# Two graph layers: a new order of operations within the turns of TensorE, ScalarE, GpSimd and the loads

### Which function is being tuned?

```python
# layer 0: hyperbolic attention (row sums _sqnorm, Moebius addition, log and exp maps)
att = jax.nn.sigmoid(left[:, :, None] + right[:, None, :] + att_b) * adj
x_local = logmap(x[:, :, None, :], x[:, None, :, :], C)
support_t = jnp.einsum('bij,bijd->bid', att, x_local)
x = _layernorm(x + expmap(x, support_t, C))
# layer 1: a message of each pair (i, j), summed over the edges
h = jax.nn.relu(hi[:, :, None, :] + hj[:, None, :, :] + b1)
y = jnp.einsum('bijk,kl->bijl', h, W2) + b2
y = _layernorm(y) * gamma + beta
out = jnp.einsum('bij,bijh->bih', adj, y)
x = _layernorm(x + out)
```

### What does the change do?

No operation and no wait is added or removed. The `body` of the loads gets a lag, so that in turn t it loads both forms of adjacency of group t-1 and the features of group t. The bodies of GpSimd, ScalarE and TensorE call the same steps in a new order, and some with another lag: TensorE does `spread_rows`, `gram` and `spread_logits` for a instead of b, `row_ranks(.., 0)` for b instead of c, and the tiles up to `gather(.., 3)` for c instead of d; GpSimd does `h_part` for c and `keep_x2` for b; ScalarE does `l0_esig`, `l0_lnd`, `l0_lse` and `l0_logs` for a, `distance(.., 1)` for b, `inv_std(.., 1)` and `squares(.., 2)` for c, and `finish` for e. VectorE's body is unchanged.

```diff
--- before.py
+++ after.py
@@ -308,13 +308,14 @@
                     sp.wait_ge(sem["rk"], g)
                     sp.dma_start(adjt[:, :], grp(adj_t, g)).then_inc(sem["adjt_loaded"], 16)
 
-            def body(a):
-                if a is not None:
-                    load_adj(a)
+            def body(a, b):
+                if b is not None:
+                    load_adjt(b)
+                    load_adj(b)
+                if a is not None:
                     load_x(a)
-                    load_adjt(a)
-
-            run_groups(sp, body, 0)
+
+            run_groups(sp, body, 1)
 
             def dense():
 
@@ -495,13 +496,17 @@
                 tt(fin1[:, :], fin1[:, :], osb[:, :], ALU.add).then_inc(sem["fin3"], 1)
 
             def body(a, b, c, d):
-                if b is not None:
+                if c is not None:
+                    h_part(c)
+                if b is not None:
+                    keep_x2(b)
                     hold(b)
                     weights_1(b)
                     weights_2(b)
+                if a is not None:
+                    cols_1(a)
+                if b is not None:
                     weights_3(b)
-                if a is not None:
-                    cols_1(a)
                 if d is not None:
                     finish_1(d)
                 if b is not None:
@@ -519,9 +524,6 @@
                     rows_2(b)
                     rows_3(b)
                     rows_4(b)
-                    h_part(b)
-                if a is not None:
-                    keep_x2(a)
 
             run_groups(pool, body, 3)
 
@@ -739,94 +741,97 @@
                 act.dma_start(grp(out, g), fo[:, :]).then_inc(sem["stored"], 16)
 
             def body(a, b, c, d, e):
-                if b is not None:
-                    l0_esig(b)
-                    l0_lnd(b)
-                if c is not None:
-                    distance(c, 1)
-                if d is not None:
-                    inv_std(d, 1)
-                if b is not None:
-                    l0_logs(b)
-                if d is not None:
-                    squares(d, 2)
+                if d is not None:
+                    relu(d, 3)
                     keep_y(d, 2)
-                    relu(d, 3)
-                if b is not None:
-                    l0_lse(b)
+                    inv_std(d, 2)
                 if a is not None:
                     l0_sqx(a)
-                if d is not None:
-                    inv_std(d, 2)
                 if b is not None:
                     l0_u(b)
                 if d is not None:
                     squares(d, 3)
+                if c is not None:
+                    l0_rs(c)
+                if d is not None:
                     keep_y(d, 3)
-                if c is not None:
-                    l0_rs(c)
-                if d is not None:
                     relu(d, 4)
+                if e is not None:
+                    finish(e)
                 if c is not None:
                     distance(c, 2)
                 if b is not None:
                     l0_w0(b)
+                if d is not None:
+                    inv_std(d, 3)
+                if b is not None:
                     l0_at(b)
+                if d is not None:
+                    keep_y(d, 4)
+                if c is not None:
+                    l0_x1t(c)
+                if b is not None:
                     l0_at2(b)
-                if c is not None:
-                    l0_x1t(c)
-                if d is not None:
-                    inv_std(d, 3)
+                if d is not None:
                     squares(d, 4)
-                    keep_y(d, 4)
                 if c is not None:
                     split0(c, 0)
+                if d is not None:
+                    inv_std(d, 4)
+                if a is not None:
+                    l0_norm(a)
+                if c is not None:
                     split0(c, 1)
-                if a is not None:
-                    l0_norm(a)
-                if d is not None:
-                    inv_std(d, 4)
-                if c is not None:
                     split1(c, 0)
                     split1(c, 1)
                 if a is not None:
                     l0_atanh(a)
+                if c is not None:
+                    split2(c, 0)
+                    split2(c, 1)
                 if e is not None:
                     store(e)
                 if c is not None:
-                    split2(c, 0)
-                    split2(c, 1)
+                    keep_x1(c)
                     distance(c, 3)
+                    relu(c, 0)
                     distance(c, 4)
-                    relu(c, 0)
                 if b is not None:
                     l0_m(b)
                     l0_sqm(b)
                 if c is not None:
                     squares(c, 0)
+                    keep_y(c, 0)
                 if a is not None:
                     l0_rows(a)
                 if c is not None:
-                    keep_y(c, 0)
+                    inv_std(c, 0)
                 if b is not None:
                     distance(b, 0)
                 if c is not None:
                     relu(c, 1)
-                    inv_std(c, 0)
+                if b is not None:
+                    l0_un(b)
                 if a is not None:
                     l0_bc(a)
-                if c is not None:
-                    keep_x1(c)
-                if b is not None:
-                    l0_un(b)
-                if d is not None:
-                    finish(d)
                 if b is not None:
                     l0_ez(b)
                 if c is not None:
+                    squares(c, 1)
                     keep_y(c, 1)
-                    squares(c, 1)
+                if a is not None:
+                    l0_esig(a)
+                    l0_lnd(a)
+                if c is not None:
                     relu(c, 2)
+                    inv_std(c, 1)
+                if a is not None:
+                    l0_lse(a)
+                    l0_logs(a)
+                if b is not None:
+                    distance(b, 1)
+                if c is not None:
+                    squares(c, 2)
 
             run_groups(act, body, 4)
             act.wait_ge(sem["stored"], 16 * groups)
@@ -1493,25 +1498,7 @@
                 last.then_inc(sem["e_ops"], 1)
 
             def body(a, b, c, d):
-                if b is not None:
-                    spread_rows(b)
-                if d is not None:
-                    turn_hot(d, 0)
-                if b is not None:
-                    gram(b)
-                if d is not None:
-                    second(d, 1)
-                    gather(d, 2)
-                if b is not None:
-                    spread_logits(b)
-                if d is not None:
-                    row_ranks(d, 4)
-                    turn_hot(d, 1)
-                if a is not None:
-                    logits_raw(a)
-                if d is not None:
-                    second(d, 2)
-                    gather(d, 3)
+                if d is not None:
                     add_rows(d, 1)
                     second(d, 3)
                     turn_hot(d, 2)
@@ -1522,8 +1509,9 @@
                     turn_x1(c)
                 if d is not None:
                     turn_hot(d, 3)
-                if c is not None:
-                    row_ranks(c, 0)
+                if a is not None:
+                    logits_raw(a)
+                if c is not None:
                     tables(c, 0)
                     tables(c, 1)
                 if d is not None:
@@ -1536,30 +1524,45 @@
                     rest1(c, 1)
                 if d is not None:
                     turn_hot(d, 4)
+                if a is not None:
+                    offsets(a)
                 if c is not None:
                     row_ranks(c, 1)
-                if a is not None:
-                    offsets(a)
-                    ranks_before(a)
-                if c is not None:
                     rest2(c, 0)
                     rest2(c, 1)
                 if d is not None:
                     add_rows(d, 4)
                 if c is not None:
+                    row_ranks(c, 2)
                     gather(c, 0)
                 if b is not None:
                     with_x_m(b)
-                if c is not None:
-                    row_ranks(c, 2)
-                if b is not None:
                     with_x(b)
+                if c is not None:
+                    second(c, 0)
                 if a is not None:
                     turn_rows(a)
-                if c is not None:
-                    second(c, 0)
+                    ranks_before(a)
+                if c is not None:
+                    gather(c, 1)
                     row_ranks(c, 3)
-                    gather(c, 1)
+                    turn_hot(c, 0)
+                if a is not None:
+                    spread_rows(a)
+                    gram(a)
```

(47 more changed lines are left out.)

### Where does the old version spend its time?

How to read it: one execution, slowest core, us unless ns; L and a number is a source line. 1 busy time by engine, 2 the same in 40 slices (tenths; PEclk the granted TensorE clock), 3 DMA queues, 4 the chain that set the end, 5 groups by cost and what they waited for, 6 DMA issues and landing times.

```text
span 570.8 us, 13394 instructions
## 1 busy us (share of the span) xinstructions
PE 500.5 (88%) x3556; PEld 362.3 (63%) x3604; DVE 468.2 (82%) x1563; ACT 442.6 (78%) x1525; POOL 308.8 (54%) x884
## 2 busy tenths in 40 slices
PE   2464999999999999999999999999999999998892
PEld 1353677676766767666766667675676766675661
DVE  3657697998899889997997999998988999966624
ACT  3534897978889787977879797977978797988661
POOL 2356456574565646574564657475564657553202
PEclk9999999998999989998999999998998999999998
DMA  6110200112120201112120111212020111000001
GB/s 163 51 60 28 75 20 26 52 38 76 38 75 28 85 20 38 57 38 75 38 76 20 57 38 39 75 38 76 28 86 18 39 56 40 20 19 20 20 20 38
DMA packets 15403, 27.17 MB, mean 48 GB/s; under 512 B 2096, under 2 KB 2864, under 8 KB 15328
## 3 DMA queue, kind: packets, MB, share of 16 engines
q1 hardware_dynamic: 10720, 17.91, 10.3%
q10 hardware_dynamic: 4608, 8.39, 3.9%
HBM read 17.91 MB, written 4.19 MB: 39 GB/s over the span
## 4 chain that ended last, share of the span: by engine, by line
PE 41%; ACT 19%; DVE 15%; issue 12%; DMA 8%; SPq 2%; POOL 1%; POOLq 0%; ACTq 0%; DVEq 0%
PE bank L1492 8%; DMA xts<-x_t 7%; PE bank L1480 6%; PE bank L1413 6%; ACT sq L719 4%; PE bank L1490 3%; PE bank L1464 3%; PE bank L1363 3%; PE bank L1463 3%; PE bank L1306 2%; DVE fbns L1149 2%; PE bank L1478 2%; DVE sj L1114 2%; ACT ht L701 2%; ACT w L624 2%
## 5 line engine op out<-in xcount | busy, mean ns | idle before, releaser
L719 ACT ACTIVATE sq<-bank 128x128 f32<-128x128 f32 x288 | 75.6, 277 | 24.1 <-PE bank L1480 23.3
L1464 PE MATMUL bank<-sj,tb 128*128 128x64 bf16 (+1 forms) x383 | 89.2, 295 | 1.8 <-issue 1.3
L1480 PE MATMUL bank<-w2c,ht 128*128 128x128 f32 x576 | 88.8, 297 | 0.0
L1463 PE MATMUL bank<-si,tb 128*128 128x64 bf16 (+1 forms) x368 | 82.6, 289 | 1.4 <-ACT tb L678 0.6
L1480 PEld LDWEIGHTS bank<-w2c,ht 128*128 128x128 f32 x576 | 73.0, 197 | 16.5 <-issue 14.6
L1492 PE MATMUL bank<-z,sit 128*128 128x128 f32 x512 | 74.1, 288 | 0.0
L1492 PEld LDWEIGHTS bank<-z,sit 128*128 128x128 f32 x512 | 61.9, 191 | 7.7
L692 ACT ACTIVATE absd<-ch,mid_all 128x512 f16<-128x512 f16 x64 | 46.6, 729 | 24.0 <-DVE si L1105 23.9
L1123 DVE TENSOR_TENSOR sit<-bank,rstd 128x512 f32<-128x512 bf16 (+1 forms) x80 | 50.4, 630 | 11.6 <-ACT rstd L729 8.0
L719 ACT ACTIVATION_READ_ACCUMULATOR sq<-bank 128x1 f32 x288 | 59.9, 208 | 0.0
L701 ACT ACTIVATE ht<-bank,b1c 128x512 f32<-128x512 f32 (+1 forms) x80 | 51.7, 646 | 4.6 <-PE bank L1464 4.6
(11 more groups left out here) (215 smaller groups left out, 1369.6 us busy)
## 6 DMA issues: line engine op xcount, KB each, us to landing
x_all<-x_n SPq DMA_DIRECT2D x16, 256.0 KB, 3.6
xts<-x_t SPq DMA_DIRECT2D x16, 256.0 KB, 3.1
adjt<-adj_t SPq DMA_DIRECT2D x16, 256.0 KB, 2.7
adjs<-adj_n SPq DMA_DIRECT2D x16, 256.0 KB, 2.8
x_all<-x1s ACTq DMA_DIRECT2D x16, 256.0 KB, 2.3
out<-fo ACTq DMA_DIRECT2D x16, 256.0 KB, 2.0
ch<-c_fp SPq DMA_DIRECT2D x1, 336.0 KB, 6.8
cf<-c_f SPq DMA_DIRECT2D x1, 192.0 KB, 2.7
```

What stands on the lines that cost most here:

```text
L719: last = fn(sq[:, cut(n)], y_ps[:, cut(n)], ACT.Square, accum_out=ss[:, s, n:n + 1])
L1463: mm(h_ps[:, cols_], tb[:, u, n, 0:128], si[:, s, cols_], start=(n == 0), stop=False)
L1464: last = mm(h_ps[:, cols_], tb[:, u, n, 128:256], sj[:, s, cols_], start=False, stop=(n == PARTS - 1))
L1480: last = mm(y_ps[:, cut(n)], ht[:, cut(n)], w2c[:, :], start=False, stop=(n == C - 1))
```

### How fast was the old version?

| | before |
|---|---|
| time, median of 3 (range) | 574.29 us (573.57 to 577.75) |
| profiled execution: time / span | 572.57 us / 570.8 us |
| mean granted TensorE clock | 0.977 |
| busy: TensorE matmul | 500.5 us (88%) |
| busy: TensorE weight load | 362.3 us (63%) |
| busy: VectorE | 468.2 us (82%) |
| busy: ScalarE | 442.6 us (78%) |
| busy: GpSimd | 308.8 us (54%) |
| chain that ended last | PE 41%, ACT 19%, DVE 15%, issue 12%, DMA 8% |

### What happened to the run time?

The kernel now needs 1.3% less time.

| | before | after |
|---|---|---|
| time, median | 575.88 us (573.57 to 577.75, 4 runs) | 568.06 us (567.69 to 568.43, 4 runs) |
| profiled execution: time / span | 572.57 / 570.8 us | 567.74 / 566.0 us |
| mean granted TensorE clock | 0.977 | 0.995 |
| busy: TensorE matmul / VectorE / ScalarE | 500.5 / 468.2 / 442.6 us | 489.9 / 463.9 / 441.0 us |

The ratio of after to before is 0.9866 (95% interval 0.982 to 0.9912): the change makes the kernel faster by 1.3%.

A forecast was written before the change was run, and what follows sets the result against it. TensorE was taken to set the steady pace, busy 31.25 of 33 us. Terms for x1t and xts waits, sit wait, gram's bank and clock summed as 574.3 - 9 - 5 + 5 - 3 = 562 us, range 548 to 578 us.

The forecast's parts named there:

- the term for the clock: TensorE's granted clock: with fewer gaps, one or two dips costing 1.65 us each should go, 3 us less.
- those for the waits: TensorE's waits: x1t and xts gone, 9 us less; sit halved, 5 us less; gram behind ranks_before, 5 us more.
- TensorE sets the pace, so a wait taken from it shortens the turn by its length: Steady part: TensorE busy 31.25 of 33 us; no operation removed, so only its idle time, clock, fill and drain can move.
- Both waits, at the tables for x1t and at logits_raw for xts, go, 9 us: TensorE: logits_raw between turn_x1 and tables covers x1t's wait and stands further behind gram; 0.58 x 16 = 9 us less.
- The clock gives back 3 us: TensorE's clock: a granted 0.95 costs 1.65 us per 33 us stretch; one or two dips should go, 3 us less.
- ScalarE's inv_std(4), moved ahead, halves the wait for sit, 5 us: ScalarE: inv_std(4) ahead of l0_norm and the second split0 halves TensorE's sit wait before add_rows(4); 0.34 x 16 = 5 us less.
- gram, close behind ranks_before, costs 0.3 us a turn, 5 us in all: TensorE's shared bank: ranks_before to gram shrinks from 9.4 to about 2.2 us, pressing VectorE and ScalarE; 5 us more.
- Fill and drain stay as they are: Pipeline's start and end: left unchanged in the sum, with no gain or loss put on them.
- The strongest way to the other side: gram waits 1 us for mask_ranks or rowst, VectorE passes it on: 1.3 us a turn, 586 us; over 1% slower: 0.19.

### Why the prediction came out right, with terms that missed on both sides

562 us were forecast, in a range of 548 to 578 us, and a gain of over 1% was held likeliest. 568.06 us were measured, with a ratio of 0.9866 to the kernel before. The direction was right. The gain was 1.3% where 2.1% were forecast, and that the sum came so near was luck in good part: the term for the clock missed by 10 us one way and those for the waits by 16 us the other.

In what follows a turn is TensorE's work from the tables product (x1t times w1c) of one group to that of the next, a fall is a stretch in which TensorE's granted clock drops from 1.00 to 0.50, and an undisturbed turn is one without a fall.

**The main cause of the measured gain** is that TensorE's clock no longer falls to half speed. In the kernel before, the load of xts stood in its queue behind a load of adjacency that waited for VectorE, and came 0.2 to 1.2 us too late for `logits_raw`; in six of thirteen steady turns the clock fell behind that wait, and those six took 13.1 us more than six of the others. The change has two parts that each remove this wait and the falls. With the new order of the loads alone the kernel took 558.0 us, a ratio of 0.9716, with a mean granted clock of 0.993 instead of 0.977; with TensorE's `logits_raw` alone moved to just ahead of the tables it took 560.5 us, a ratio of 0.9776. With `logits_raw` put back and the rest of the change kept, the falls stayed away (567.35 us). No run has the change with the old order of the loads, so what the move of `logits_raw` adds beside the loads is not shown. **The main cause that the gain is no larger** is ScalarE's new order: with ScalarE's body put back and the rest of the change kept, the kernel took 556.35 us, 11.7 us less than the whole change.

Point by point:

- *TensorE sets the pace, so a wait taken from it shortens the turn by its length.* This step failed. With `logits_raw` alone moved, TensorE waited neither for x1t nor for xts, and a turn took 31.24 us where the undisturbed turns before took 31.23 us on average; new waits of 0.32 us for ht and 0.26 us for sit had come up. Which engine sets the turn is not shown. VectorE was busy 29.2 to 29.5 us of most undisturbed turns before and waited only 1.4 us in them for other engines.
- *Both waits, at the tables for x1t and at logits_raw for xts, go, 9 us.* That for xts went; that for x1t fell from 0.35 to 0.16 us. The reason given for xts was that `logits_raw` stands 9 us further behind `gram`, the last reader of the old xts. But before, the adjacency load that stands ahead of it in the queue waited for VectorE in all 15 groups, and the load of xts waited for `gram` only twice. A later `logits_raw` hides the late load, an earlier place in the queue makes the load early, and each does it alone. The 9 us did not come: the undisturbed turn did not become shorter.
- *The clock gives back 3 us.* This term was the one of the sum that was furthest too small. The falls were seen, but only one or two of them were expected to go. Six turns with a fall took 13.1 us more than six of the others, and all six falls were gone. The profile before had the size: a mean granted clock of 0.977 over 570.8 us is 0.023 x 570.8 = 13 us of clock, by estimate. And each fall began within 3 us of the start of `logits_raw`, the one step of a steady turn that waited for a load.
- *ScalarE's inv_std(4), moved ahead, halves the wait for sit, 5 us.* This step failed. The wait went from 0.68 to 0.62 us. Already before, what inv_std(4) writes was there 1.8 us before VectorE's instruction that writes sit began. That instruction stands behind a four-column one, which took 1.14 us before and 0.95 us after beside GpSimd's 1.27 us product, and 0.20 us where it did not meet it. With ScalarE's body put back, in which inv_std(4) comes later, the wait for sit was absent from the steady turns.
- *gram, close behind ranks_before, costs 0.3 us a turn, 5 us in all.* No wait arose at `gram`. A new loss did arise, in another place and larger: `row_ranks(0)` and the step behind it waited 0.80 + 0.27 us in most turns, and the undisturbed turn grew by 0.55 us, 7.2 us over 13 turns, where the terms for the waits together had it 9 us shorter over 16 groups. Putting `row_ranks(0)` back alone left the time at 568.33 us, so the wait shows there and does not arise there.
- *Fill and drain stay as they are.* Nearly so: the first full turn began 1.1 us later and the drain took the same time, 68.4 us against 68.3.
- *The strongest way to the other side* was a turn made 1.3 us longer by VectorE with none of the clock given back. The undisturbed turn did become longer, by 0.55 us, but with no wait at `gram`; the clock's part went the other way.

What failed is thus the reading of a wait by its own length and by the engine it names. The prediction took ScalarE's distance to the wait for sit as the lever, where VectorE's queue and GpSimd's instruction beside it set the moment; and it counted the wait for xts by its 0.23 us, where that length was worth nothing and what followed it cost 2.2 us in nearly every second turn.

The Trainium skill, "TensorE: Matmul & The Clock Gate", section "Part 1: The HAM clock gate", has the gate set TensorE's clock to half or full rate by how busy the engine has been. The stretches agree on the two levels, 0.50 and 1.00, and on a gap in TensorE's work ahead of each fall. In no run here does the gap's length alone tell whether a fall comes: in the kernel before, a wait of 0.38 us for xts had none behind it in one turn and a wait of 0.29 us had one in another, and with `logits_raw` put back a wait of 1.01 us ahead of the tables never had one.

### What carries over to other kernels?

Look at what stands right ahead of each fall of the clock, and price that wait by the whole turn that holds it, not by its own length. In one run here two waits went, 0.35 us and 0.2 to 1.2 us long, and only the falls behind one of them came back as time. A load that comes a little late is first sought in its queue: what stands ahead of it there, and what does that wait for; a second buffer does not help a load that is held up by its neighbour (573.51 us with two buffers, 558.04 us with the queue reordered). And where a reordering touches several engines, put one engine's order back at a time: here one part alone was worth 2.8%, another cost 11.7 us, and the sum hid both.

### What did the runs show of the hardware?

- **The clock falls behind short waits.** Falls to a granted clock of 0.50 followed waits of 0.29 to 1.16 us of TensorE in the kernel before. Of the eight kernels without a wait ahead of `logits_raw` in their steady turns, the changed one among them, seven had no fall there in the profiled execution; in the eighth, four falls came with another wait, 1.03 us for z behind one of 0.34 us, which stood in all thirteen turns. What sets apart the waits that bring a fall from those that don't stays open. In the kernel with two buffers for xts, by the granted clock in stretches of 1 us, the six falls began 64.8 to 64.9 us apart, behind waits of 0.29 to 1.20 us; so the moment of a wait may count beside its length, and no run isolates it.
- **GpSimd holds up VectorE.** A four-column instruction of VectorE took 0.20 us alone and 0.95 us beside a 128x512 product of GpSimd, and ended within 0.03 us of it. The Trainium skill, "SBUF — State Buffer", section "Who interferes with whom", says that the two engines share one pair of ports under an exclusive lock, so that one blocks the other; the trace agrees, down to the end of the wait. The loss is not a constant of the kernel but hangs on which instructions meet: in most undisturbed turns VectorE was busy 29.2 to 29.5 us before, 29.1 us after the change, and 27.5 us with ScalarE's body put back, for the same instructions.
- **A removed wait came back elsewhere at nearly its full size.** Three kernels with the new ScalarE order idled in different places (0.80 + 0.27 us, 1.35 us, and 0.34 + 1.03 us), and their undisturbed turns were all about 31.8 us. Two kernels without the wait for xts, one with the loads reordered and one with `logits_raw` moved, had turns of 31.2 us, as long as the undisturbed ones before.
